# A recommendation tower on one core: two more tables looked up on TensorE in one unit, and two lookups moved between the gram steps

## The chip, the cores and the metric

The kernel runs on one core of a Trainium2 chip. The metric is device time in microseconds (us), the median of several executions. Engines are named PE (TensorE's matmuls), PEld (its weight loads), DVE (VectorE), ACT (ScalarE), POOL (GpSimd) and SP (SyncE, which here only starts transfers).

## The reference

For each of 2048 samples, 26 embedding rows of 128 numbers are looked up, the dense vector is put ahead of them, all 351 products of pairs of the 27 vectors are formed, and a tower of three layers follows:

```python
e = jnp.stack([tbl_0[ids[:, 0]], ..., tbl_25[ids[:, 25]]], axis=1)
combined = jnp.concatenate([dense_output[:, None, :], e], axis=1)        # 2048 x 27 x 128
interactions = jnp.einsum('bfd,bgd->bfg', combined, combined)
z = jnp.concatenate([dense_output, interactions[:, iu, ju]], axis=1)     # pairs f < g
h = jnp.concatenate([z, r_dense_output], axis=1)
h = jnp.maximum(h @ W_top1 + b_top1, 0.0)                                # 607 -> 512
h = jnp.maximum(h @ W_top2 + b_top2, 0.0)                                # 512 -> 256
y = h @ W_top3                                                           # 256 -> 1
```

All is float32. Fifteen tables have 1000 rows, five 1250, five 12500 and one 125000.

## The kernel before, in words

The batch goes in U = 8 **units** of 256 samples, each of two **tiles** t of 128. The instruction order of every engine is written out by hand, with semaphores between the engines, so no engine overtakes in its own list.

**Two ways to look up.** Sixteen tables are gathered: POOL starts one indirect DMA per tile and table, 32 in each unit (L337), into `emb[t]`. A group g of four tables is turned on PE (`turn(u, t, g)`, L685, four transposes into bank `tp[n % 2]`), and ACT copies it into `embT` (`turned`). POOL may gather group (t, g) of unit u+1 once PE has turned that of unit u. The other ten tables of 1000 rows lie in SBUF, each split into a high and a low part (`tab_hi`, `tab_lo`). DVE writes the one-hot matrix of a table and unit into `hot[n % 2]` (`make_hot`, 8 instructions, L378), PE multiplies (`look_up(v, k)`, 16 matmuls, L667) into `op[n % 2]`, and ACT copies the bank into `embT` (`looked_up(v, k)`).

**The unit on PE** (u from 1 to 6), in order: `grams(u,0,0)`, `turn(u,1,2)`, `layer_1(u-1,0)`, `grams(u,0,1)`, `turn(u,1,3)`, `layer_1(u-1,1)`, `grams(u,1,0)`, `layer_2(u-1)`, `grams(u,1,1)`, then the ten lookups of unit u+1 with six turns between them (`T_AFTER = {1: (0,0), 2: (0,1), 4: (0,2), 5: (0,3), 7: (1,0), 9: (1,1)}`: after lookup 1 comes group (0,0), and so on), then `layer_3(u-1)`. A gram step (L696) is 128 small matmuls; with b == 0 it first waits until ACT has evicted every lookup and turn that it reads:

```python
def grams(u, t, b):
    if b == 0:
        wait_of_parity(pe, tp_free, number(u, t, NG - 1))
        wait_of_parity(pe, op_free, (u + 1) * NX - 1)
    wait(pe, gp_free[b], u * TILES + t)
```

Unit 0 has no tower of a unit before it, and takes lookups (1,0) and (1,1) among its gram steps. Unit 7 has no lookups behind it.

**ACT** evicts in the same order: `gram_out` after each gram step, `hidden_1`, `hidden_2` for the tower, then the loop over k with `looked_up`, `turned`, the conversion of ids to float (`to_float`, L491) and, after k = 7, `cut_pairs(u)`, which needs the pairs read back from DRAM. Its list has all of unit u's `gram_out` ahead of `looked_up(u+1, 0)`. `look_up` k waits for the bank of lookup k-2 to be evicted and for its one-hot matrix, which DVE starts when lookup k-2 is done.

**SP** writes the gram of a unit to `scratch` in DRAM after its last `gram_out` (L253, L254), reads it back as rows of pairs (L183, 15 reads), and loads ids, dense vectors, and at the start the tables through four staging buffers (`load_table`, L223; ACT writes the high part, DVE the low part, `cut_table`), then the weights in six pieces. Ahead of pieces 0 and 1, `w3` and `b2` it waits for the low part of the last table (`tab_lo_done`), and ACT waits for `w3` and `b2` (`s_small`) before its first `gram_out`.

**The end.** In unit 7 only gram steps, two turns and the tower of unit 6 remain, then the pairs of the last unit go through DRAM while 54 transposes keep PE busy (L724), and the last tower runs.

Of the kernel before, what the change touches and what calls it, by code (L numbers as in the profile page):

```python
# [6 lines left out]
ONE_HOT = 10  # L7
STEP = 13


def dlrm_tower_kernel(nc, dense, ids, ids_hot, tables, tables_hot, w_top1, b_top1, w_top2, b_top2, w_top3, scratch, out):
# [10 lines left out]
    NX = len(tables_hot)  # L22
# [6 lines left out]
    GROUPS = [range(g, min(g + 4, NV)) for g in range(0, NV, 4)]  # L29
    NG = len(GROUPS)  # L30
# [28 lines left out]
    with ctx:  # L59
# [23 lines left out]
        pairs_hi = sb_("pairs_hi", [ZP + 1, ZC, N], fp32r)  # L83
        pairs_lo = sb_("pairs_lo", [ZP + 1, ZC, N], fp32r)
# [17 lines left out]
        STAGE_OF = [0, 1, 2, 3, 1, 0, 2, 3, 0, 3]  # L102
        EMB1_FREE = [max(k for k in range(NX) if STAGE_OF[k] == s) + 1 for s in (1, 1, 2, 2)]
# [3 lines left out]
        assert VC * D <= F * R and NX == len(STAGE_OF) and M2 * N == H1 and NV == 16  # L107
# [66 lines left out]

        def wait_of_parity(eng, semaphores, last):

            for b in range(2):
                wait(eng, semaphores[b], (last - b) // 2 + 1)
# [18 lines left out]

        T_AFTER = {1: (0, 0), 2: (0, 1), 4: (0, 2), 5: (0, 3), 7: (1, 0), 9: (1, 1)}
# [10 lines left out]
        def _(sp):  # L209
            def load_chunk(v, c):  # L210
                if v >= U:
                    return
                sp.wait_ge(hot_made, (v - 1) * NX + 2 * c + 2)
# [87 lines left out]
            for u in range(U):  # L301
                load_chunk(u + 2, 0)
# [12 lines left out]
                for c in range(1, NC):  # L315
                    load_chunk(u + 2, c)

        @block.gpsimd
        def _(pool):
# [7 lines left out]
            for u in range(U):  # L327
                for t in range(TILES):
                    for g, vectors in enumerate(GROUPS):
# [6 lines left out]
                        for f in vectors:  # L336
# [30 lines left out]
        def _(dve):  # L367
            def make_hot(v, k):
                n = v * NX + k
# [5 lines left out]
                dve.wait_ge(idx_float, v * NC + k // 2 + 1)  # L375
                ids_of = idx_hot[k // 2][0:VP, k % 2 * N:(k % 2 + 1) * N]
# [4 lines left out]
            def cut_table(k):  # L381
                dve.wait_ge(tab_hi_done, k + 1)
                nc.vector.tensor_tensor(flat(tab_lo[:, k, :, :]), stage[STAGE_OF[k]][0:VP, :],
                                        flat(tab_hi[:, k, :, :]).bitcast(fp32), ALU.subtract).then_inc(tab_lo_done, 1)
# [43 lines left out]
            def cut_pairs(u):  # L428
                dve.wait_ge(pairs_hi_done, u + 1)
                nc.vector.tensor_tensor(flat(pairs_lo[:, :, :]), flat(pairs[0:ZP + 1, :, :]),  # L430
                                        flat(pairs_hi[:, :, :]).bitcast(fp32), ALU.subtract).then_inc(pairs_cut, 1)
# [7 lines left out]
            for k in range(NX):  # L439
                cut_table(k)  # L440
                make_hot(0, k)
            make_hot(1, 0)
            make_hot(1, 1)
            dve.wait_ge(tab_lo_done, NX)
            nc.vector.memset(pairs[96:P, ZC - 1, :], 1.0).then_inc(s_ones, 1)
            for u in range(U):
# [14 lines left out]
                for k in range(NX):  # L461
                    if k + 2 < NX:
                        make_hot(u + 1, k + 2)
                    else:
                        make_hot(u + 2, k + 2 - NX)
# [8 lines left out]
                    if k == PAIRS_AFTER:  # L474
# [3 lines left out]
        def _(act):  # L478
# [3 lines left out]
            def to_float(v, c):  # L482
# [7 lines left out]
                act.wait_ge(s_idx_hot[c], 16 * (v + 1))  # L490
                nc.scalar.activation(ids_of, ids_of.bitcast(i32), ACT.Identity, bias=less_row[0:VP, :]).then_inc(idx_float, 1)  # L491

            def cut_table(k):
                s = STAGE_OF[k]
                act.wait_ge(s_stage[s], 32 * len([i for i in range(k + 1) if STAGE_OF[i] == s]))
                copy(flat(tab_hi[:, k, :, :]), stage[s][0:VP, :]).then_inc(tab_hi_done, 1)
# [9 lines left out]
            def looked_up(v, k):  # L506
                n = v * NX + k
                act.wait_ge(op_full[n % 2], n // 2 + 1)
                copy(embT[:, :, 0:P * F].rearrange("p t (b f) -> p t b f", f=F)[:, :, :, NV + 1 + k],
                     op[n % 2][:, 0:N].rearrange("p (t b) -> p t b", b=P)).then_inc(op_free[n % 2], 1)  # L510

            def turned(u, t, g):
                vectors = GROUPS[g]
# [19 lines left out]
            def cut_pairs(u):  # L533
# [3 lines left out]
                copy(flat(pairs_hi[:, :, :]), flat(pairs[0:ZP + 1, :, :])).then_inc(pairs_hi_done, 1)  # L537
# [44 lines left out]
            for k in range(NX + 2):  # L582
                if k < NX:
                    cut_table(k)
# [8 lines left out]
            for u in range(U):  # L593
# [25 lines left out]
                else:  # L619
                    to_float(1, 1)  # L620
# [14 lines left out]
                if u:  # L635
                    to_float(u + 1, 1)
                floats = FLOAT_AFTER if u else FLOAT_OF_1
                for k in range(NX):
                    looked_up(u + 1, k)
                    if k in T_AFTER:  # L640
                        turned(u + 1, *T_AFTER[k])
                    if k in floats:
                        to_float(u + 1, floats[k])
                    elif k == NX - 3:
                        to_float(u + 2, 0)
                    if u == 0 and k == 1:
                        cut_piece(5)
                    if k == PAIRS_AFTER:
                        cut_pairs(u)
                if u:  # L650
                    result(u - 1)
# [6 lines left out]
        def _(pe):  # L658
            def look_up(v, k):
                n = v * NX + k  # L660
# [4 lines left out]
                for c in range(VC):  # L665
                    for part_of in (tab_hi, tab_lo):
                        last = nc.tensor.matmul(op[n % 2][:, 0:N], part_of[:, k, c, :], hot[n % 2][:, c, :],  # L667
                                                start=(c == 0 and part_of is tab_hi),
                                                stop=(c == VC - 1 and part_of is tab_lo))
# [9 lines left out]
            def turn(u, t, g):  # L679
                vectors = GROUPS[g]  # L680
                n = number(u, t, g)
                pe.wait_ge(s_emb[t][g], (u + 1) * 16 * len(vectors))
# [5 lines left out]
            def grams(u, t, b):  # L688
                if b == 0:
                    wait_of_parity(pe, tp_free, number(u, t, NG - 1))  # L690
                    wait_of_parity(pe, op_free, (u + 1) * NX - 1)
# [104 lines left out]
            for u in range(U):  # L796
# [23 lines left out]
                if u:  # L820
                    layer_1(u - 1, 1)
                grams(u, 1, 0)
                if u:
                    layer_2(u - 1)
                else:
                    look_up(1, 1)
                grams(u, 1, 1)
                for k in range(NX):
                    if u or k > 1:
                        look_up(u + 1, k)  # L830
                    if k in T_AFTER:
                        turn(u + 1, *T_AFTER[k])
                if u:
                    layer_3(u - 1)
            last_tower()
# [65 lines left out]
```

## Time and profile before

| | us |
|---|---|
| median of 3 runs | 371.67 (369.67 to 373.4) |
| the profiled execution, its own time | 369.34 |
| its span, first to last instruction | 367.5 |
| PE busy / PEld busy | 333.6 (91%) / 317.2 (86%) |
| POOL busy | 255.3 (69%) |
| ACT busy / DVE busy | 213.3 (58%) / 192.0 (52%) |

Around the span lie 1.84 us. Busy time of POOL counts no issuing gap between two gathers, so that 69% is an engine without rest for most of the span. Matmuls overlap, so their durations are longer than the distance between two starts; the distances are what adds up.

### The profile page before, as it was taken

The page shows a single profiled execution, that of the slowest core. Times are in us where ns is not written, and L with a number is a line of the kernel's source. Part 1 is how long each engine was busy: PE and PEld are TensorE (multiplying, and loading weights), DVE is VectorE, ACT ScalarE, POOL GpSimd, SP SyncE. Part 2 cuts the span into 40 slices and gives each one's busy share as a digit, 9 for nine tenths or more (in the row PEclk, how much of TensorE's full clock was granted, in tenths as well). Part 3 has the DMA queues.
Part 4 walks back from the last instruction along what each step waited for, and adds up shares of the span by engine and source line. Part 5 has one row for each costly group of instructions (what it writes and reads, how often), then busy time and mean ns, then how long its engine had stood idle before and what let it go on. Part 6 is the DMA issues. An engine that isn't in the chain of part 4 may idle for free.

```text
span 367.5 us, 14538 instructions
## 1 busy us (share of the span) xinstructions
PE 333.6 (91%) x6331; PEld 317.2 (86%) x6331; DVE 192.0 (52%) x710; ACT 213.3 (58%) x304; POOL 255.3 (69%) x264
## 2 busy tenths in 40 slices
PE   3886767899999989998999999998999999998997
PEld 1876657898899979997999889997899889997996
DVE  5999453674168622873168523872178523850111
ACT  5696554675366734784476745774377644763422
POOL 6787777777777777777777777777777777773000
PEclk9999986999999999999999999999999999998999
DMA  7975752763256324552365325553265225411230
GB/s 219 250 183 161 217 158 53 265 174 93 75 202 150 109 73 148 153 165 82 74 211 161 102 64 184 136 152 84 68 214 157 84 61 191 108 50 40 90 99 1
DMA packets 34240, 48.36 MB, mean 132 GB/s; under 512 B 19770, under 2 KB 21690, under 8 KB 34177
## 3 DMA queue, kind: packets, MB, share of 16 engines
q1 hardware_dynamic: 25084, 30.53, 27.0%
q0 software_dynamic: 8192, 16.79, 18.1%
q8 instruction: 50, 0.82, 0.9%
q10 hardware_dynamic: 901, 0.11, 0.2%
q14 instruction: 13, 0.11, 0.1%
HBM read 36.91 MB, written 10.49 MB: 129 GB/s over the span
## 4 chain that ended last, share of the span: by engine, by line
PE 49%; POOL 31%; issue 12%; DMA 5%; DVE 2%; ACT 1%; POOLq 0%; SPq 0%
POOL emb L337 31%; PE op L667 20%; PE wp L676 12%; PE gp L696 8%; PE tp L685 4%; DMA emb<-in_tbl,idx 4%; PE gp L724 2%; DVE hot L378 1%; DMA more<-in_W_top 1%; DMA idx<-in_ids 1%; PE wp L778 0%; POOLq L59 0%; DVE w_lo L389 0%; PE op L709 0%; PE wp L748 0%
## 5 line engine op out<-in xcount | busy, mean ns | idle before, releaser
L337 POOL DMA_INDIRECT emb<-in_tbl,idx x256 | 254.4, 994 | 79.5 <-issue 76.5
L378 DVE TENSOR_SCALAR hot<-idx_hot 125x256 fp32r<-125x256 f32 x640 | 149.2, 305 | 68.1 <-PE op L667 56.4
L667 PE MATMUL op<-hot,tab_hi 125*128 125x256 f32 x640 | 164.9, 296 | 7.9 <-DVE hot L378 6.9
L667 PE MATMUL op<-hot,tab_lo 125*128 125x256 f32 x640 | 159.6, 287 | 0.0
L667 PEld LDWEIGHTS op<-hot,tab_hi 125*128 125x128 f32 x640 | 124.9, 195 | 10.4 <-DVE hot L378 8.5
L667 PEld LDWEIGHTS op<-hot,tab_lo 125*128 125x128 f32 x640 | 125.1, 196 | 0.0
L480 ACT ACTIVATE embT<-tp 128x512 f32<-128x512 f32 x64 | 82.6, 1291 | 8.8 <-PE tp L685 8.7
L480 ACT ACTIVATE embT<-op 128x256 f32<-128x256 f32 x80 | 55.8, 700 | 41.4 <-PE op L667 40.1
L696 PE MATMUL gp<-embT 128*32 128x27 f32 x4096 | 54.7, 196 | 8.5 <-issue 5.1
L696 PEld LDWEIGHTS gp<-embT 128*32 128x32 f32 x4096 | 45.8, 110 | 18.0 <-issue 13.1
L480 ACT ACTIVATE gram<-gp 128x432 f32<-128x432 f32 x32 | 30.1, 939 | 47.2 <-PE gp L696 47.2
L685 PE MATMUL tp<-ident,emb 128*128 128x128 f32 x256 | 39.7, 277 | 10.1 <-DMA emb<-in_tbl,idx 9.9
L400 DVE SCALAR_TENSOR_TENSOR h_lo<-wp,h_hi 128x512 fp32r<-128x512 f32 x14 | 9.7, 692 | 68.4 <-ACT h_hi L563 63.9
L685 PEld LDWEIGHTS tp<-ident,emb 128*128 128x128 f32 x256 | 28.9, 140 | 12.0 <-DMA emb<-in_tbl,idx 11.5
L491 ACT ACTIVATE idx_hot<-idx_hot,less_row 125x512 f32<-125x512 int32 x35 | 24.2, 691 | 0.0
L676 PE MATMUL wp<-pairs_hi,wz_hi 117*128 117x256 f32 (+1 forms) x84 | 24.1, 287 | 0.0
L676 PE MATMUL wp<-pairs_lo,wz_hi 117*128 117x256 f32 (+1 forms) x84 | 24.1, 287 | 0.0
L676 PE MATMUL wp<-pairs_hi,wz_lo 117*128 117x256 f32 (+1 forms) x84 | 24.1, 287 | 0.0
L563 ACT ACTIVATE h_hi<-wp 128x512 fp32r<-128x512 f32 x14 | 8.4, 598 | 20.3 <-PE wp L676 20.3
L676 PEld LDWEIGHTS wp<-pairs_lo,wz_hi 117*128 117x128 f32 (+1 forms) x84 | 16.6, 197 | 0.0
L676 PE MATMUL wp<-h_hi,w_hi 128*128 128x256 f32 x56 | 16.3, 291 | 0.2 <-DVE h_lo L400 0.2
L676 PEld LDWEIGHTS wp<-pairs_hi,wz_hi 117*128 117x128 f32 (+1 forms) x84 | 16.5, 196 | 0.0
(103 smaller groups left out, 269.8 us busy)
## 6 DMA issues: line engine op xcount, KB each, us to landing
idx_hot<-in_ids_hot SPq DMA_DIRECT2D x35, 256.0 KB
scratch<-gram SPq DMA_DIRECT2D x7, 864.0 KB
emb<-in_tbl,idx POOLq DMA_INDIRECT x256
scratch<-gram SPq DMA_DIRECT2D x7, 416.0 KB
spare<-scratch SPq DMA_DIRECT2D x77, 27.0 KB
emb<-in_tbl SPq DMA_DIRECT2D x4, 448.0 KB
gram<-in_tbl SPq DMA_DIRECT2D x3, 448.0 KB
spare<-in_tbl SPq DMA_DIRECT2D x3, 448.0 KB
```

The source lines that it names most:

```text
L337: nc.gpsimd.indirect_dma_start(emb[t][:, f, :], None, tables[f], bass.IndirectOffsetOnAxis(ap=idx[:, u * TILES + t, f:f + 1], axis=0),).th ...
L378: last = nc.vector.tensor_scalar(hot[n % 2][:, c, :], ids_of, float(c), None, ALU.is_equal)
L400: nc.vector.scalar_tensor_tensor(flat(h_lo[:, half, :]), wp[a][:, :], 0.0, flat(h_hi[:, half, :]).bitcast(fp32), ALU.max, ALU.subtract).th ...
L480: return nc.scalar.activation(dst, src, ACT.Copy)
L491: nc.scalar.activation(ids_of, ids_of.bitcast(i32), ACT.Identity, bias=less_row[0:VP, :]).then_inc(idx_float, 1)
L563: nc.scalar.activation(flat(h_hi[:, half, :]), wp[a][:, :], ACT.Relu).then_inc(h_hi_done, 1)
L667: last = nc.tensor.matmul(op[n % 2][:, 0:N], part_of[:, k, c, :], hot[n % 2][:, c, :], start=(c == 0 and part_of is tab_hi), stop=(c == VC ...
L676: last = nc.tensor.matmul(o, w, x, start=(i == 0), stop=(i == len(all_) - 1))
L685: last = nc.tensor.transpose(tp[n % 2][:, i * P:(i + 1) * P], emb[t][:, f, :], ident[:, :])
L696: last = nc.tensor.matmul(gp[b][32 * j:32 * j + 32, q * F:(q + 1) * F], embT[:, t, at:at + 32], embT[:, t, at:at + F], start=True, stop=True)
L724: nc.tensor.transpose(gp[i % 2][:, 0:P], ident[:, :], ident[:, :])
```

## The change

- In unit 1 twelve tables are looked up on PE: two of the five gathered tables of 1000 rows join the ten. Groups (0,3) and (1,3) of unit 1 then hold two vectors in place of four, and POOL starts 28 gathers for unit 1, not 32. The two tables are staged and cut as numbers 10 and 11 behind the ten others, into buffers that the tower needs only later (`h_hi`, `h_lo`; `pairs_hi`, `pairs_lo` and the new `rest_hi`, `rest_lo`). Their ids come by one more load into `idx_hot[0]`.
- `SP` and `ACT` wait for twelve low parts where they waited for ten, and `gram_out(0,0,0)` waits for them too, since table 10 is staged in `gram`.
- In units 1 to 6 `look_up(u+1, 0)` goes ahead of `grams(u,1,0)` and `look_up(u+1, 1)` ahead of `grams(u,1,1)`. After that step come `layer_3(u-1)`, `turn(u+1,0,0)`, `turn(u+1,0,1)`, and then lookups 2 to 9 with the other turns where they were. ACT's list keeps its order of evictions; `to_float(u+1, 1)` and `result(u-1)` move within it.
- In unit 0 `cut_pairs(0)` comes after the twelfth lookup.

```diff
         def _(pe):
...
-                if v == 0:
+                if v == 0 or k >= NX:
                     pe.wait_ge(tab_lo_done, k + 1)
...
                 turn(u, 1, 3)
                 if u:
                     layer_1(u - 1, 1)
+                    look_up(u + 1, 0)
                 grams(u, 1, 0)
                 if u:
                     layer_2(u - 1)
-                else:
-                    look_up(1, 1)
+                look_up(u + 1, 1)
                 grams(u, 1, 1)
-                for k in range(NX):
-                    if u or k > 1:
-                        look_up(u + 1, k)
-                    if k in T_AFTER:
-                        turn(u + 1, *T_AFTER[k])
                 if u:
                     layer_3(u - 1)
+                for k in range(look_ups(u + 1)):
+                    if k > 1:
+                        look_up(u + 1, k)
+                    if k in T_WITH:
+                        turn(u + 1, *T_WITH[k])
...
+        T_WITH = {0: (0, 0), 1: (0, 1), 4: (0, 2), 5: (0, 3), 7: (1, 0), 9: (1, 1)}
...
+        def look_ups(v):
+
+            return NT if v == MORE_UNIT else NX
...
+        def vectors_of(u, g):
+            return [f for f in GROUPS[g] if u != MORE_UNIT or f < NV - MORE]
...
+            def load_more_ids():
+                sp.wait_ge(hot_made, look_up_number(MORE_UNIT, 1) + 1)
+                sp.dma_start(idx_hot[0][:, :].bitcast(i32), ids_more.to_broadcast([P, 2 * N])).then_inc(s_idx_hot[0], 16)
...
-            for k in range(4, NX):
+            for k in range(4, NT):
                 load_table(k)
             load_chunk(1, 0)
             load_piece(2)
-            sp.wait_ge(tab_lo_done, NX)
+            sp.wait_ge(tab_lo_done, NT)
...
             def gram_out(u, t, b):
-                if u and t == 0 and b == 0:
-
-                    act.wait_ge(s_scratch, u * 32)
+                if t == 0 and b == 0:
+                    act.wait_ge(tab_lo_done, NT)
+                    wait(act, s_scratch, u * 32)
```

## Rows read from the trace of the kernel before

**Rows 1.** POOL's gathers: count, durations (ns), and idle time ended by PE (us, times).

```profile
L337 POOL DMA_INDIRECT emb<-in_tbl,idx x256: 940/947/1602, 3.2 to 334.4; - x128
...
  PE tp L685: 1.2, 4
```

**Rows 2.** Waits of PE from 85 to 340 us: releaser, us in total, times, longest.

```profile
PE tp L685 <- DMA emb<-in_tbl,idx: 5.9, 5, 1.7
PE gp L696 <- issue: 1.9, 3, 1.1
```

**Rows 3.** Timeline of PE, first and last of these five: start, us, instruction, idle before.

```profile
132.37 0.66 PE L685 MATMUL tp<-ident,emb 128*128 128x128 f32 x4 [1.10 <-DMA emb<-in_tbl,idx]
...
333.18 0.66 PE L685 MATMUL tp<-ident,emb 128*128 128x128 f32 x4 [1.68 <-DMA emb<-in_tbl,idx]
```

**Rows 4.** Chain of work that ended last, the two halves of layer 1 in unit 7.

```profile
333.84 4.37 PE wp L676 x24
...
340.01 2.84 PE wp L676 x24
```

**Rows 5.** Busy time by stretch: PE, PEld, DVE, ACT, POOL, then PEclk, DMA share, GB/s.

```profile
247.50:288.50 41.00, 39.59 (x789) 38.04 (x791) 21.47 (x85) 24.73 (x36) 31.25 (x33) 1.00 0.44 130
...
333.60:338.20 4.60, 4.60 (x33) 4.46 (x34) 0.00 (x0) 1.19 (x1) 1.43 (x2) 0.63 0.17 44
```

**Rows 6.** Timeline of PE: lookups and turns of unit 5, then a unit's last turn and layer 3.

```profile
205.16 0.60 PE L685 MATMUL tp<-ident,emb 128*128 128x128 f32 x4
205.60 0.95 PE L778 MATMUL wp<-w,spare 128*128 128x1 f32 x8
206.48 0.31 PE L696 MATMUL gp<-embT 128*32 128x27 f32 x13
...
224.35 0.39 PE L667 MATMUL op<-hot,tab_hi 125*128 125x256 f32 x1
...
228.29 0.60 PE L685 MATMUL tp<-ident,emb 128*128 128x128 f32 x4
228.65 0.36 PE L667 MATMUL op<-hot,tab_hi 125*128 125x256 f32 x1
```

**Rows 7.** Timeline of PE, then ACT, where unit 1 begins, with no layer 3 ahead.

```profile
82.62 0.60 PE L685 MATMUL tp<-ident,emb 128*128 128x128 f32 x4
83.78 0.41 PE L696 MATMUL gp<-embT 128*32 128x27 f32 x27 [0.56 <-ACT embT L480]
...
82.82 0.68 ACT L480 ACTIVATE embT<-op 128x256 f32<-128x256 f32 x1 [0.51 <-PE op L667]
```

**Rows 8.** Timeline of ACT behind the last gram step of unit 4.

```profile
224.79 0.96 ACT L480 ACTIVATE gram<-gp 128x432 f32<-128x432 f32 x1 [1.37 <-PE gp L696]
225.54 0.68 ACT L491 ACTIVATE idx_hot<-idx_hot,less_row 125x512 f32<-125x512 int32 x1
```

**Rows 9.** Timeline of DVE, a one-hot matrix in unit 1.

```profile
112.56 1.96 DVE L378 TENSOR_SCALAR hot<-idx_hot 125x256 fp32r<-125x256 f32 x8 [0.30 <-PE op L667]
```

**Rows 10.** Timeline of SP's queue at the start, and landing time of `b2` (us, last number).

```profile
28.72 0.76 SPq L223 DMA_DIRECT2D spare<-in_tbl  x2
...
35.45 0.73 SPq L230 DMA_DIRECT2D spare<-in_W_top  x2
...
b<-in_b_top SPq DMA_DIRECT2D x1, 1.0 KB, 3.6
```

**Rows 11.** Timeline of ACT at the start.

```profile
33.10 1.06 ACT L480 ACTIVATE tab_hi<-spare 125x1024 fp32r<-125x1024 f32 x1 [1.42 <-DMA spare<-in_tbl]
...
42.50 0.92 ACT L480 ACTIVATE gram<-gp 128x432 f32<-128x432 f32 x1 [0.62 <-PE gp L696]
...
48.23 1.22 ACT L480 ACTIVATE embT<-tp 128x512 f32<-128x512 f32 x1 [3.87 <-PE tp L685]
```

**Rows 12.** Timeline of SP's queue, then ACT: unit 4's pairs read back, and cut.

```profile
230.70 5.57 SPq L183 DMA_DIRECT2D spare<-scratch  x15
...
244.34 0.83 ACT L480 ACTIVATE pairs_hi<-spare 118x768 fp32r<-118x768 f32 x1
```

More of the change, by code:

```diff
@@ L7, with dlrm_tower_kernel @@
 ONE_HOT = 10
+MORE = 2
 STEP = 13
-def dlrm_tower_kernel(nc, dense, ids, ids_hot, tables, tables_hot, w_top1, b_top1, w_top2, b_top2, w_top3, scratch, out):
+def dlrm_tower_kernel(nc, dense, ids, ids_hot, ids_more, tables, tables_hot, w_top1, b_top1, w_top2, b_top2, w_top3, scratch, out):
     fp32 = mybir.dt.float32
@@ L301, in _ @@
             for u in range(U):
-                load_chunk(u + 2, 0)
+                if u == 0:
+                    load_more_ids()
+                else:
+                    load_chunk(u + 2, 0)
                 if u + 1 == U:
@@ L314, in _ @@
                 read_pairs(u)
-                for c in range(1, NC):
+                for c in list(range(1, NC)) + ([] if u else [0]):
                     load_chunk(u + 2, c)
@@ L328, in _ @@
                 for t in range(TILES):
-                    for g, vectors in enumerate(GROUPS):
+                    for g in range(NG):
                         if u:
@@ L473, in _ @@
                         cut_piece(5)
-                    if k == PAIRS_AFTER:
+                    if k == (PAIRS_AFTER if u else NT - 3):
                         cut_pairs(u)
@@ L495, in cut_table @@
                 act.wait_ge(s_stage[s], 32 * len([i for i in range(k + 1) if STAGE_OF[i] == s]))
-                copy(flat(tab_hi[:, k, :, :]), stage[s][0:VP, :]).then_inc(tab_hi_done, 1)
+                for chunks, hi, _ in table_parts(k):
+                    last = copy(hi, stage[s][0:VP, chunks.start * D:chunks.stop * D])
+                last.then_inc(tab_hi_done, 1)
             def cut_piece(i):
@@ L634, in _ @@
                 gram_out(u, 1, 1)
-                if u:
-                    to_float(u + 1, 1)
                 floats = FLOAT_AFTER if u else FLOAT_OF_1
-                for k in range(NX):
+                for k in range(look_ups(u + 1)):
                     looked_up(u + 1, k)
@@ L641, in _ @@
                         turned(u + 1, *T_AFTER[k])
+                    if u and k == 2:
+                        result(u - 1)
                     if k in floats:
@@ L659, in look_up @@
             def look_up(v, k):
-                n = v * NX + k
+                n = look_up_number(v, k)
                 pe.wait_ge(hot_made, n + 1)
                 wait(pe, op_free[n % 2], (n - 2) // 2 + 1)
-                if v == 0:
+                if v == 0 or k >= NX:
                     pe.wait_ge(tab_lo_done, k + 1)
[L665 to L669, printed above, removed]
+                for chunks, hi, lo in table_parts(k):
+                    for c in range(chunks.start, chunks.stop):
+                        at = (c - chunks.start) * D
+                        for part in (hi, lo):
+                            last = nc.tensor.matmul(op[n % 2][:, 0:N], part[:, at:at + D], hot[n % 2][:, c, :],
+                                                    start=(c == 0 and part is hi), stop=(c == VC - 1 and part is lo))
                 last.then_inc(op_full[n % 2], 1)
@@ L861 @@
     one_hot = sorted(by_size[:ONE_HOT])
-    gathered = [i for i in range(n_tables) if i not in one_hot]
+    more = sorted(by_size[ONE_HOT:ONE_HOT + MORE])
+    gathered = [i for i in range(n_tables) if i not in one_hot and i not in more] + more
     order = [0] + [i + 1 for i in gathered + one_hot]
@@ L882 @@
     ids_hot = ids_rows[:, one_hot].reshape(-1, unit, ONE_HOT).transpose(0, 2, 1).reshape(-1, ONE_HOT * unit)
+    ids_more = ids_rows[unit:2 * unit, more].T.reshape(1, -1)
     ids_of = ids_rows[:, gathered].reshape(-1, TILE, len(gathered)).transpose(1, 0, 2).reshape(TILE, -1)
@@ L888 @@
     hot = feed("ids_hot", ids_hot)
+    hot_more = feed("ids_more", ids_more)
     tables = [feed(f"tbl_{i}", np.asarray(inputs[f"tbl_{i}"])) for i in gathered]
-    tables_hot = [feed(f"tbl_{i}", np.asarray(inputs[f"tbl_{i}"])) for i in one_hot]
+    table_of = dict(zip(gathered, tables))
+    tables_hot = [feed(f"tbl_{i}", np.asarray(inputs[f"tbl_{i}"])) for i in one_hot] + [table_of[i] for i in more]
     w1 = feed("W_top1", w_top1)
@@ L896 @@
     out = nc.dram_tensor("out_y", (TILE, dense.shape[1] // TILE), mybir.dt.float32, kind="ExternalOutput").ap()
-    dlrm_tower_kernel(nc, dense, ids, hot, tables, tables_hot, w1, b1, w2, b2, w3, scratch, out)
+    dlrm_tower_kernel(nc, dense, ids, hot, hot_more, tables, tables_hot, w1, b1, w2, b2, w3, scratch, out)
     r = run_bass_kernel_spmd(nc, [arrays], core_ids=[0])
```

105 lines of the change are left out of this document (68 added, 37 removed).

## The prediction

> **What bounds the kernel now.** I read the waits first, then the timelines of PE and POOL side by side, and the chain of waits last. POOL has no rest: 256 gathers start between 3.2 and 334.4 us, one every (334.4 - 3.2) / 255 = 1.30 us, and in the whole run it waits for PE four times, 1.2 us in all [rows 1]. PE has almost none either: from 85 to 340 us it waits 5.9 us in five places for gathered rows, and 1.9 us for nothing that the profile shows, inside gram steps [rows 2]. The first of the five waits comes at 132.37 us, the last, 1.68 us, in unit 7 [rows 3]. A unit takes 41.0 us, and PE is busy 39.6 of it [rows 5]; POOL needs 32 x 1.30 = 41.6 on the mean. So the two run neck and neck: POOL sets the pace, and PE's own work is 5.9 us short of it over the last six units. What POOL is given back counts only as far as PE can follow; whatever PE gets on top counts in full once those 5.9 us are used up. That is the question here, since the change moves work from the one to the other and rearranges PE's list.
>
> The last wait has a second price. It is followed by a stretch in which the granted clock was 0.63 on the mean, between the full level of 2.4 GHz and the lower of 1.2 [rows 5], and the half of layer 1 in it took 4.37 us on the chain where the next half took 2.84 [rows 4]. That is 1.5 us lost.
>
> **Part by part, POOL.** Four gathers fewer: 4 x 1.30 = 5.2 us. POOL then ends 5.2 us earlier, and no gather can hold PE before PE is itself 5.2 us faster at unit 7 than now. The converse wait, POOL for a turn of the unit before, stays slack: POOL starts unit 6 at about 334.4 - 63 x 1.30 = 252.5 us, and the turn that it needs, (5,0,0), was issued at 228.29 [rows 1, 6]: 24 us of slack, of which POOL's lead and a later PE take some 12.
>
> **PE's added work.** A pair of lookups takes 228.29 - 224.35 = 3.94 us from start to start [rows 6], so lookups 10 and 11 of unit 1 add 3.9. Of the turns, two groups lose two of four transposes; a turn between lookups costs 228.65 - 228.29 = 0.36 us, 0.44 with the slower start behind it [rows 6], so half of two turns takes off 0.4. The new places of lookups 0 and 1 start one more run of large matmuls in each unit, about 0.1 us each time, 0.6 for six units.
>
> **PE's new waits** are the larger part. Take 0 as the time at which PE leaves `grams(u,1,1)`, the 224.35 of [rows 6].
>
> (1) End of the lookups. `grams(u+1,0,0)` needs the eviction of lookup 9. Now the last turn (0.44) and layer 3 (206.48 - 205.60 = 0.88) lie between, and hide it [rows 6]. With layer 3 moved ahead only the turn is left. Unit 1 has no layer 3 today, and shows this case: from the turn at 82.62 to the gram step at 83.78 are 1.16 us, of which 0.44 are the turn, so 0.72 are a wait, and ACT's eviction ran until 83.50 [rows 7]. Units 2 to 7 get it new: 6 x 0.72 = 4.3 us.
>
> (2) Start of the lookups. Lookup 2 now comes at 0.88 (layer 3) + 0.36 + 0.44 (two turns) = 1.7. It needs the bank of lookup 0, which ACT evicts behind the last `gram_out`: that starts at 0.44, the next instruction 0.75 behind it, at 1.19 [rows 8], the eviction takes 0.7 [rows 7] and PE follows 0.2 later, at 2.1. Wait 0.4, in six units 2.4 us.
>
> (3) The one-hot matrix of lookup 4. DVE starts it when lookup 2 is done, 0.2 us after PE has gone on, and needs 1.96 [rows 9]; PE has only lookup 3 (1.96) to do in between, where today a turn of 0.36 helps. It comes some 0.36 late, against 0.13 today by the pairs of lookups there, 1.4 us in six units.
>
> The bounds: (1) is at least the 0.56 that the row itself calls a wait, 3.4 in all. (2) and (3) can be nothing if ACT's and DVE's hand-over are quicker by some tenths than I take them, and 5 together if slower. I see no gain beneath zero in them, since PE waits for neither today.
>
> **The start.** Table 11 is staged in `spare` behind table 9. Table 9's load was started at 28.72 [rows 10] and ACT cut it at 33.10 [rows 11], 4.4 us later. SP gets past the low part of table 9 at 35.45 [rows 10]. So table 11 lands about 39.7, ACT and DVE are through with it at 42.1, and behind that wait on SP are queued pieces 0 and 1, `w3` and `b2`, now started from 35.45, then from 42.1. `b2` takes 3.6 to land [rows 10], so ACT may pass `s_small` at 42.1 + 0.73 + 0.8 + 3.6 = about 47 and evict gram step (0,0,0) then, 4.5 later than the 42.50 of [rows 11]. Who waits for that: ACT's next turn stood at 48.23 behind 3.87 us of idling [rows 11]; with two weight cuts of 0.6 ahead it comes at about 49.2. Lookup 9 of unit 0 is evicted 1.2 us later too, behind the cut of table 11. I take 1.0 us. It could be 0, and at most the whole 4.5. PE is unbound by POOL after it, so it counts.
>
> **What comes back.** The waits for gathers, 5.9 us [rows 2]; the lower clock behind the last, 1.5 [rows 4, 5]; and of the unexplained pauses two lie in gram steps that now follow a lookup, about 1.3 of 1.9 [rows 2].
>
> **Sum.** Costs 3.9 - 0.4 + 0.6 + 4.3 + 2.4 + 1.4 + 1.0 = 13.2. Gains 5.9 + 1.5 + 1.3 = 8.7. Net +4.5 us: the profiled execution's own 369.34 would become 373.8, and the median of the runs, 2.3 above that execution, 371.67 + 4.5 = 376.2. Then POOL ends some 10 us ahead of PE's need, and PE alone sets the end. With (1) at its lower bound, (2) and (3) near nothing it is +0.5, with the start at 3 us and (2) and (3) at 5 it is +8.
>
> The rest is hidden. The twelve-table cuts lie on ACT and DVE, which idle in the first 40 us; conversions of ids are ACT work between evictions, 0.7 us each; POOL waits for nobody.
>
> **Rivals.**
>
> *PE has the room.* If lookups 0 and 1 between the gram steps let DVE and ACT run ahead as they are meant to, so that (1) to (3) do not show (the eviction would have to end 0.7 us sooner), the sum is 13.2 - 8.1 - 8.7 = -3.6, or 368.0; at the very best POOL's 5.2 and the clock's 1.5 come back, 365.0. For it: PE's waits of today are all small, and it gains time in the gram steps. Against it: the wait in [rows 7] is this very sequence. The Trainium skill, "Trainium Kernel Development and Optimization", section "Reading a trace", says that the busy share of matmuls misleads, and that of weight loads tells how much room TensorE has; that share is 86%, so by that rule 50 us are free, and the 3.5 us of lookups would vanish in them: this rival. The row of a unit speaks against it: weight loads are busy 38.0 of 41.0 us [rows 5] and PE's waits in it are below 1.5.
>
> *The start slips.* One more table in the chain load, cut, free, load, ahead of SP's weights: if the weight pieces then come 4.5 us late and the tower of unit 0 with them, +3.5 on top of the sum, 379.7. It decides from the point where ACT has no idle time left in front of turn (0,1,2): there are 3.87 us [rows 11]. The queue is already full of loads then.
>
> *ACT waits for the pairs.* The reads of a unit's pairs are all started by 230.70 + 5.57 = 236.27, at 11.9 on the scale above, and the cut stands at 244.34, at 20.0 [rows 12]. In the new order it comes earlier by the two lookups (3.9) less layer 3 and the waits (1.5): at 17.6. With 3.6 us to land, as `b2` [rows 10], the pairs are there at 15.5. Only 2.1 us are left. If landing takes longer than that allows, ACT stops in front of lookups 8 and 9, their evictions hold the next gram step, and each microsecond is paid six times: one us late is +6, 382. This is the slower end, with its own place; today's slack is 4.5 us.
>
> *The change isn't effective at all* can't be: fewer gathers are in the list whatever else happens.
>
> **Chances.** About 1% (3.7 us) is what a measurement of this kernel can tell from no change. The forecast, 372 to 380, has 0.53, of which 0.22 lie within 1% and 0.31 above. PE has the room: 0.25, of which 0.17 faster by over 1%. The start slips: 0.13, nearly all slower. ACT waits for the pairs: 0.06. The remainder, 0.03, is no change. Faster 0.17, within 1% 0.34, slower 0.49. The range leaves out the pairs and the best third of the room: 367.0 to 380.0. The forecast's own range is 372.2 to 379.7.
>
> **What would show it.** Right: no wait of PE for `emb<-in_tbl` behind unit 1; one wait of about 0.6 us for ACT's `embT` before the first gram step of each of units 2 to 7, and one of 0.4 at lookup 2; a unit of 41.3 to 41.6 us; the last gather started near 329 us, with PE in unit 6's lookups; no stretch at the lower clock behind 300 us; layer 1 twice 2.9 us in unit 7. First gram step of unit 1 at about 88.7 instead of 83.78. Wrong: units of 40.5 us or less (the waits are not there), a wait of ACT for `spare<-scratch` in units 1 to 6 (the pairs), first gram step of unit 1 behind 91 (the start), or a new stretch at the lower clock between gram steps.

## The result, and the profile after

Four runs of the changed kernel gave a median of 380.97 us (377.87 to 385.85), four of the kernel before beside them 371.5. The ratio is 1.0217 [1.0157, 1.0278]; on the 371.67 of the forecast that is 379.7 us (377.5 to 382.0), within the range of 367.0 to 380.0 by 0.3 us and 3.5 us above the 376.2 forecast. So it is 2.2% slower, where 1.2% was forecast: the sign was right, the size about half. Some executions of every kernel run as a whole over 1.5% longer than its fastest; the ratios leave them out, and experiments 3 and 11, whose profiled execution was one of them, have no row in the table of stages. The changed kernel was profiled at 379.81 us, with a span of 378.0. A second set of six runs, taken later, gave 1.0199 [1.0136, 1.0263].

The page of the changed kernel: busy time and share of each engine, the two lines of slices that matter, a DMA queue, and the chain by engine.

```profile
span 378.0 us, 14625 instructions
PE 340.5 (90%) x6359; PEld 322.9 (85%) x6359; DVE 195.7 (52%) x729; ACT 214.1 (57%) x310; POOL 253.9 (67%) x260
POOL 6787777777777777777777777777777777710000
PEclk9989965999999999998999999999999999998999
q8 instruction: 50, 0.82, 0.9%
PE 70%; POOL 9%; issue 7%; ACT 7%; DVE 4%; DMA 3%; SPq 0%; DVEq 0%
```

POOL stops four slices before the end, PE runs through: PE now sets the end, as forecast. Its weight loads are busy 85%. The Trainium skill, "Trainium Kernel Development and Optimization", section "Performance Expectations", under "Reading a trace", takes that share as a good measure of how close a kernel is to its limit. By that measure 55 us of the run are free. In the rows of a unit it is 92% (37.92 of 41.00 us, with matmuls busy 39.97), so only some 18 of the 55 lie in the six units; the others lie at the start and the end:

```profile
217.90:258.90 41.00, 39.97 (x784) 37.92 (x785) 21.45 (x86) 24.45 (x36) 31.26 (x32) 1.00 0.47 130
344.40:347.80 3.40, 3.40 (x17) 3.40 (x18) 0.00 (x0) 0.00 (x0) 0.00 (x0) 0.50 0.02 5
```

(Busy time by stretch, columns as in [rows 5]. The second row is half of layer 1 in unit 7, at a granted clock of 0.50: the lower level, 1.2 GHz.)

The waits of PE from 85 to 340 us (releaser, us in total, times, longest), answering to [rows 2], then the gathers, answering to [rows 1]:

```profile
PE gp L753 <- ACT embT L528: 3.6, 6, 1.0
PE gp L753 <- issue: 3.5, 2, 1.8
PE op L725 <- DVE hot L423: 0.4, 2, 0.2
L382 POOL DMA_INDIRECT emb<-in_tbl,idx x252: 940/947/2357, 3.2 to 331.9; - x126
```

The 5.9 us for gathered rows are gone. In their place stands one wait per unit for ACT's eviction ahead of the first gram step: 1.0 us in unit 1, 0.53 in each of the others. The timeline of PE in units 4 to 7 shows both kinds of wait and the new run of lookups:

```profile
216.75 0.60 PE L742 MATMUL tp<-ident,emb 128*128 128x128 f32 x4
217.89 1.82 PE L753 MATMUL gp<-embT 128*32 128x27 f32 x128 [0.53 <-ACT embT L528]
...
239.63 0.63 PE L742 MATMUL tp<-ident,emb 128*128 128x128 f32 x4
...
240.73 0.36 PE L725 MATMUL op<-hot,tab_hi 125*128 125x256 f32 x1
...
244.39 0.28 PE L725 MATMUL op<-hot,tab_hi 125*128 125x256 f32 x1
...
244.85 0.39 PE L725 MATMUL op<-hot,tab_hi 125*128 125x256 f32 x1
...
340.53 1.28 PE L753 MATMUL gp<-embT 128*32 128x27 f32 x128 [0.53 <-ACT embT L528]
341.74 0.66 PE L742 MATMUL tp<-ident,emb 128*128 128x128 f32 x4
342.16 0.37 PE L733 MATMUL wp<-dense_hi,wd_hi 128*128 128x256 f32 x1
344.27 0.49 PE L733 MATMUL wp<-dense_lo,wd_hi 128*128 128x256 f32 x1 [1.74 <-issue]
```

Layer 3 and two turns (from 239.63) are followed at 240.73 by lookup 2, with no wait on record. Lookup 4 starts at 244.85, some 0.3 us late. At 342.16 PE stops for 1.74 us for nothing that the profile shows; behind it comes the row at clock 0.50 above.

### The profile page after: what moved, and what is told of

Its sections match the earlier page's. It is cut to its first block, busy times and chain, and to the rows that moved or that the text cites. A ratio compares the mean times of both kernels' runs of the same rounds, so it can differ in the third digit from the quotient of the medians.

```text
span 378.0 us, 14625 instructions
## 1 busy us (share of the span) xinstructions
PE 340.5 (90%) x6359; PEld 322.9 (85%) x6359; DVE 195.7 (52%) x729; ACT 214.1 (57%) x310; POOL 253.9 (67%) x260
## 4 chain that ended last, share of the span: by engine, by line
PE 70%; POOL 9%; issue 7%; ACT 7%; DVE 4%; DMA 3%; SPq 0%; DVEq 0%
PE op L725 31%; PE wp L733 17%; PE gp L753 13%; POOL emb L382 9%; PE tp L742 5%; ACT embT L528 4%; DVE hot L423 3%; DMA emb<-in_tbl,idx 2%; PE gp L781 2%; ACT gram L528 1%; DMA more<-in_W_top 1%; ACT idx_hot L539 1%; DMA idx<-in_ids 1%; PE wp L835 1%; DVE w_lo L436 0%
## 5 line engine op out<-in xcount | busy, mean ns | idle before, releaser
L423 DVE TENSOR_SCALAR hot<-idx_hot 125x256 fp32r<-125x256 f32 x656 | 151.8, 303 | 71.1 <-PE op L725 68.3
L528 ACT ACTIVATE embT<-tp 128x512 f32<-128x512 f32 x64 | 81.6, 1275 | 3.0 <-PE tp L742 2.8
L753 PE MATMUL gp<-embT 128*32 128x27 f32 x4096 | 54.1, 198 | 13.7 <-issue 6.5
L733 PEld LDWEIGHTS wp<-pairs_hi,wz_lo 117*128 117x128 f32 (+1 forms) x84 | 16.6, 198 | 0.0
```

The lines of the kernel that those rows point to most:

```text
L423: last = nc.vector.tensor_scalar(hot[n % 2][:, c, :], ids_of, float(c), None, ALU.is_equal)
L528: return nc.scalar.activation(dst, src, ACT.Copy)
L733: last = nc.tensor.matmul(o, w, x, start=(i == 0), stop=(i == len(all_) - 1))
L753: last = nc.tensor.matmul(gp[b][32 * j:32 * j + 32, q * F:(q + 1) * F], embT[:, t, at:at + 32], embT[:, t, at:at + F], start=True, stop=True)
```

## The experiments

The expectations call their theories by letters and say what each stands for. Experiments 1 and 2 split the change in two.

**1. The order alone.** Ten tables, ids and waits as before, with PE's and ACT's lists in the new order. Of each edit the part in PE's list is shown; ACT's `result(u-1)` moves along with layer 3, and here `to_float(u+1, 1)` moves too.

```diff
 (from the kernel before)
                 if u:
                     layer_1(u - 1, 1)
+                    look_up(u + 1, 0)
                 grams(u, 1, 0)
...
+                look_up(u + 1, 1)
                 grams(u, 1, 1)
+                if u:
+                    layer_3(u - 1)
                 for k in range(NX):
-                    if u or k > 1:
+                    if k > 1:
                         look_up(u + 1, k)
```

> The kernel before with the new order of PE and ACT alone, ten tables in every unit. Theory A (the new waits are the cost, and they first fill the time that PE spent waiting for gathers): PE's unit grows by about 0.9 us, 5.4 over units 1 to 6, the 5.9 us of waits for gathered rows nearly vanish, the gram steps that begin units 2 to 7 each wait 0.5 for ACT, and the time stays within 1% of before, 0.998 to 1.008. Theory B (the order by itself makes the loss): 1.012 or more. Theory C (the place of the 16 KB instruction packets decides): on top of A, pauses of 1 to 2 us at stream positions 193 past a multiple of 256, as many as fall at the end of a gram step, 2 to 5 of them.

374.01 us, ratio 1.0012 [0.9964, 1.006]: no change that can be told, as theory A has it. The waits of PE from 88 to 342 us:

```profile
PE gp L694 <- issue: 3.6, 2, 2.0
PE gp L694 <- ACT embT L481: 3.2, 6, 0.5
```

The waits for ACT are there in full, and none for gathered rows is left: with ten tables the new waits take the place of the old ones.

**2. The tables alone.** Twelve tables in unit 1, PE's later list as before: the diff of experiment 1 taken back from the changed kernel. In ACT's list `to_float(u+1, 1)` alone stays at its new place.

> The changed kernel with the old order of PE (lookups 0 and 1 and layer 3 behind the gram steps), twelve tables in unit 1. Theory A (both parts are needed for the loss, as each alone is paid out of the waits for gathers): 3.5 us of lookups and 3.4 at the start against 5.9 + 1.5 that come back, so 0.995 to 1.008 of before. Theory B (the added table costs its whole 7 us wherever it stands): 1.017 to 1.022. The first gram step of unit 1 stands at about 91 us in either, as in the changed kernel.

375.51 us, ratio 1.0042 [0.9992, 1.0093]: no change that can be told, theory A again. Neither part alone makes the 2%.

**3. Layer 3 back behind the lookups**, in the changed kernel.

```diff
                 grams(u, 1, 1)
-                if u:
-                    layer_3(u - 1)
                 for k in range(look_ups(u + 1)):
...
                         turn(u + 1, *T_WITH[k])
+                if u:
+                    layer_3(u - 1)
```

> The changed kernel with layer 3 back behind the last lookup. Theory A (layer 3 hides one wait for ACT only, and moving it back opens the other): the 0.53 us ahead of the first gram step go, but lookup 2 then waits about 1 us for the eviction of lookup 0, so 0 to 3 us more than the changed kernel, 1.02 to 1.03 of before. Theory B (moving layer 3 was the mistake): 3 us less than the changed kernel, 1.012 to 1.015 of before.

382.09 us, ratio 1.0161 [1.0069, 1.0253]. That interval reaches over both theories, so the waits decide. The waits of PE from 85 to 340 us:

```profile
PE op L725 <- ACT embT L528: 5.4, 6, 0.9
PE gp L753 <- issue: 3.5, 2, 2.3
PE gp L753 <- ACT embT L528: 1.0, 1, 1.0
PE op L725 <- DVE hot L423: 0.7, 3, 0.3
```

The wait before the gram step is gone from units 2 to 7, as the sum has it. In its place each unit waits 0.9 us at lookup 2. One layer 3 of 0.88 us can cover one hand-over of ACT's, at either end. That is theory A.

**4. The small loads ahead of the table pieces**, in the changed kernel.

```diff
-            sp.wait_ge(tab_lo_done, NT)
-            load_piece(0)
-            load_piece(1)
             sp.dma_start(w3[:, :], w_top3).then_inc(s_small, 16)
             sp.dma_start(b2[:, :], b_top2).then_inc(s_small, 16)
             for c in range(1, NC):
                 load_chunk(1, c)
+            sp.wait_ge(tab_lo_done, NT)
+            load_piece(0)
+            load_piece(1)
```

> The changed kernel with w3, b2 and the ids of unit 1 loaded ahead of the wait for the twelfth table, only weight pieces 0 and 1 behind it. Theory A (the start is late since those loads came late and met the last gathers of unit 0): turn (0,1,3), which waited 2.1 us for its rows and came at 53.5, comes 1.5 to 3 us earlier, and the first gram step of unit 1 at 88 to 89.5 instead of 91.1; 1.01 to 1.016 of before. Theory B (the loads are not what holds it, the added table itself is): first gram step at 90.5 to 91.5, 1.02 to 1.025.

379.45 us, ratio 1.0133 [1.0078, 1.0188], first gram step of unit 1 at 91.03 where the changed kernel had 91.11. The ratio lies where theory A had it and the gram step where theory B had it. ACT's first eviction of a gram step waited for `b2` in the changed kernel, as forecast:

```profile
48.50 0.92 ACT L528 ACTIVATE gram<-gp 128x432 f32<-128x432 f32 x1 [4.38 <-DMA b<-in_b_top]
```

Here it started at 45.09 without that wait, and PE reached unit 1 no earlier. So the wait that the start's term was argued from is real, but in this profile it is not what makes PE late. It is one profile of each kernel, and whether the ratio below that of the changed kernel (1.0217 and 1.0199, measured at other times) is a gain isn't shown.

**The pauses.** In these traces every long stop of PE between 95 and 352 us for nothing that the profile shows stands at the same place of a grid. If all of PE's instructions (weight loads, matmuls and the waits on semaphores between them) are numbered by their start, it follows number 193, 449, 705 and so on, every 256. Queue q8 carries 0.82 MB in 50 packets, 16 KB each. Theory C is that PE runs out of its list there when 256 instructions have gone by too fast, in the small matmuls of a gram step. Four kernels put small matmuls ahead of PE's list, which shifts the grid against the work by twice their number:

```diff
+            for i in range(48):
+                nc.tensor.matmul(gp[1][0:32, 0:F], ident[:, 0:32], ident[:, 0:F], start=True, stop=True)
             pe.wait_ge(s_ones_row, 2)
```

**5, 6, 7.** 48 of them in the kernel before, in the changed kernel, and in that of experiment 2.

> The kernel before with 48 tiny matmuls (the gram form, into a bank that is overwritten later) at the head of PE's list, where PE idles; the result is the same. They shift the rest of PE's list by 96 instructions against the 16 KB packets of 256. Theory C (a pause comes where a packet's end falls in the last matmuls of a gram step): counted from the trace of before, with this shift no packet ends there between 100 and 350 us; the pauses of 1.3, 0.8, 0.5 and 0.4 us at 100, 137, 208 and 302 us go. The kernel is bound by gathers there, so only a part is won: 0.99 to 0.999. Theory D (the pauses are chance or belong to the place in the program): they stay at the same gram steps; 0.998 to 1.004.

> The changed kernel with the same 48 tiny matmuls. Theory C: the three pauses of 1.7 to 2.1 us (gram steps (2,0,1), (3,0,0), unit 7) go, and new ones can only come at 92, 126, 191 and 320 us of the old trace, where a packet then ends within or right behind a gram step, each at a position 193 past a multiple of 256 of the new list. If these are milder, 2 to 6 us less than the changed kernel, 1.005 to 1.018. Theory D: pauses at the old gram steps, 1.02.

> Twelve tables in unit 1, the old order of PE, and the 48 tiny matmuls. Theory C: without them this kernel lost 1.9, 1.8, 1.6, 1.5, 0.9 and 0.6 us in pauses between 95 and 345 us; with them one packet end is left near a gram step's end (at 93 us). 4 to 7 us less than without, so 0.985 to 0.995 of before, faster than either kernel. Theory D: 1.004 as without.

Ratios 1.001 [0.9968, 1.0053], 1.0117 [1.0041, 1.0193] and 0.9975 [0.9923, 1.0028]. The first is theory D's, the second theory C's with an interval that reaches almost to the other's 1.02, the third lies between the two. In the profile of experiment 7 the pauses of units 1 to 6 still took 7.4 us, against 6.8 in that of experiment 2, so its time owes nothing to them.

**8.** 20 of them in the changed kernel.

> The changed kernel with 20 tiny matmuls, a shift of 40 instructions; one look for the places of the pauses. Theory C: pauses only at positions 193 past a multiple of 256, now at other points of the program: those of gram steps (2,0,1), (3,0,0) and of unit 7 gone, candidates at 98, 133 and 232 us of the old trace. Theory D: the old ones.

376.11 us in one run. That looked like a gain of 5 us, so it was timed beside the kernel that it came from.

**9, 10.** The changed kernel again with nothing altered, and experiment 8 timed.

> The changed kernel with nothing altered, on the same chip and in the same call as the two below, so that their times can be set against it and not only against the kernel before. Every theory expects its first ratio again, 1.016 to 1.028. Theory C (TensorE pauses where 256 instructions of its list run out in the last small matmuls of a gram step): in the profile the pauses lie at the numbers of the list where they lay in the first one (1217, 4033, 5313, 11713), each up to 2.1 us, since the list is the same; theory D (the pauses are chance events of an execution) expects other numbers.

> The changed kernel with 20 small matmuls (40 instructions) ahead of all of TensorE's work, whose results are overwritten; its one look earlier gave 376.1 us, now it is timed. Theory C: the list's boundaries fall elsewhere in the gram steps, the pauses come at the numbers of the look (2241, 8897, 10177), two or three long ones in place of four: 1 to 4 us less than the unpadded kernel beside it, a ratio to the kernel before of 1.008 to 1.018. Theory D: the shift does nothing, the two agree within 0.3%.

380.15 us, ratio 1.0199 [1.0136, 1.0263], and 380.5 us, 1.0191 [1.0123, 1.0259]. On one chip this shift does nothing that can be told. On the place theory C was right. The timeline of PE, first of the changed kernel in its first profile, then in its second, then with 20 matmuls ahead:

```profile
137.85 0.64 PE L753 MATMUL gp<-embT 128*32 128x27 f32 x49
140.15 0.27 PE L753 MATMUL gp<-embT 128*32 128x27 f32 x9 [1.66 <-issue]
...
174.31 1.36 PE L753 MATMUL gp<-embT 128*32 128x27 f32 x111
177.50 0.33 PE L753 MATMUL gp<-embT 128*32 128x27 f32 x8 [1.83 <-issue]
```

```profile
144.16 0.27 PE L753 MATMUL gp<-embT 128*32 128x27 f32 x9 [1.92 <-issue]
...
178.09 1.52 PE L753 MATMUL gp<-embT 128*32 128x27 f32 x128 [0.54 <-ACT embT L528]
...
345.50 0.38 PE L733 MATMUL wp<-dense_lo,wd_hi 128*128 128x256 f32 x1 [1.49 <-issue]
```

```profile
138.13 2.08 PE L753 MATMUL gp<-embT 128*32 128x27 f32 x128
...
174.19 1.77 PE L753 MATMUL gp<-embT 128*32 128x27 f32 x128 [0.54 <-ACT embT L528]
...
301.86 0.32 PE L753 MATMUL gp<-embT 128*32 128x27 f32 x5 [1.99 <-issue]
```

The same program stops nine matmuls before the end of the same gram step in both profiles (140.15 and 144.16). The step at 178.09 has no stop where it had one of 1.83 us at 177.50. With the list shifted neither step stops (138.13 and 174.19), and steps of units 5 and 6 do. So the grid says where PE can stop, and each execution decides whether it does. Over all fourteen profiles there are 52 stops without a releaser between 95 and 352 us with over 0.6 us from one start to the next. All 52 follow a number of the grid, in the shifted lists too, and each ended 1.2 to 1.6 us after a packet of q8 had landed. On the size theory C was wrong: from the first gram step of unit 1 to that of unit 7 the pauses of over 0.3 us take 3.0, 5.9 and 5.5 us in three profiles of the kernel before, and 2.5 to 5.7, mean 3.9, in six of the changed one.

**11. A candidate**: twelve tables, the old order, the early loads of experiment 4, and 76 small matmuls.

> A candidate: twelve tables in unit 1, the order of TensorE's and ScalarE's work in the later units as in the kernel before, weights and biases of layer 3 and the ids of unit 1 loaded ahead of the table pieces, and 76 small matmuls (152 instructions) ahead of TensorE's work, a shift at which the fewest boundaries of the list fall at the end of a gram step of units 1 to 7 (worked out from the instruction list of the kernel with twelve tables alone). Theory C: at most three pauses over 0.5 us between 85 and 352 us, 369 to 372 us, ratio 0.990 to 1.000. Theory D: as with the other shift and the later loads, ratio 0.998 to 1.004.

377.56 us, ratio 1.0064 [1.001, 1.0118], with six pauses over 0.5 us from 85 to 352 us, where at most three were expected. Picking the shift from the list of another kernel did not work. No kernel of this study is measurably faster than the kernel before; the nearest is experiment 7, 0.9975, within its uncertainty.

**12. The kernel before again**, for a second profile of it.

> The kernel before with nothing altered, for a second profile of it. Theory S (the loss is made before the first gram step of unit 1, by two more tables there; ten profiles with twelve tables have that step at 88.7 to 94.9 us, mean 91.5, three with ten tables at 82.2 to 87.1, mean 84.4): the step starts at 82 to 87 us. Theory N (the three were early by chance): at 88 us or later. From there to the first gram step of unit 7, 246 to 250 us by either, with pauses of TensorE in it at other places of the list than in kernels with a shifted list.

374.43 us in one run. The first gram step of unit 1 started at 86.48 us, inside the expected 82 to 87. Its waits of PE from 85 to 340 us:

```profile
PE gp L696 <- issue: 3.8, 4, 1.6
PE tp L685 <- DMA emb<-in_tbl,idx: 2.2, 2, 1.6
PE wp L676 <- issue: 1.0, 1, 1.0
```

## Where the time went

The starts of the first gram steps of units 0, 1 and 7 cut each profile into stages. Twelve profiles, in us:

```
kernel                       to unit 0  unit 0  units 1-6  unit 7 on   span
before                            40.3    43.5      245.8       37.9  367.5
before, again (12)                43.2    43.3      249.9       36.2  372.6
before, shifted list (5)          42.7    39.5      249.6       37.1  369.0
order alone (1)                   44.0    43.1      249.6       35.5  372.2
tables alone (2)                  44.1    47.8      248.0       35.6  375.5
tables alone, shifted (7)         44.0    45.6      246.4       35.8  371.8
changed                           42.8    48.3      249.4       37.5  378.0
changed, again (9)                47.3    47.6      247.2       35.7  377.7
changed, early loads (4)          42.9    48.2      250.0       36.0  377.0
changed, shifted by 96 (6)        43.8    47.3      248.4       35.4  375.0
changed, shifted by 40 (8)        43.8    45.2      250.0       35.3  374.3
changed, shifted by 40 (10)       45.2    43.5      255.4       35.0  379.1
```

Between the three of the kernel before and the six of the changed one the means differ by +6.8 us up to unit 1, +1.6 in units 1 to 6, and -1.3 from unit 7 on: +7.1, which agrees with the ratios (2.0 to 2.2% are 7.4 to 8.1 us). The forecast, put into the same stages, was +4.5 (3.9 - 0.4 + 1.0), +3.2 (0.6 + 4.3 + 2.4 + 1.4 - 4.2 - 1.3) and -3.2 (-1.7 - 1.5): of the 5.9 us of waits for gathered rows, the last 1.7 stand in unit 7 [rows 3]. **By these means two stages make the miss, the start with 2.3 us and the end with 1.9; units 1 to 6 took 1.6 less than forecast.** Single executions spread by 4 to 6 us at the start, and two standard errors of that difference are 3 us, so 2.3 alone is not clear of the spread.

The tables account for the start: the two profiles with tables alone reach unit 1 at 91.9 and 89.6 us, like the changed kernel, and the order alone at 87.1, near the kernel before (82.2 to 86.5).

The order makes the units longer. With the waits for gathered rows and the pauses taken off, and without the units in which the clock fell, a unit took 39.7 us in the old order (mean of 24, the same with ten and with twelve tables) and 40.7 in the new (mean of 36). That is 1.07 us a unit, 6.4 in six, or 5.7 with ten tables alone.

Why the parts don't add lies in the waits. With ten tables in the old order PE waits 5.9, 2.2 and 3.9 us for gathered rows up to 352 us in three profiles, a mean of 4.0. In this time added work costs nothing, and it can be filled once. The tables cost 6.0 at the start (the means of all twelve profiles), the order 6.4 behind it. Alone they leave 2.0 and 1.7 us over, where the runs have 1.6 (-0.9 with the shifted list) and 0.4, with intervals up to 3.5 and 2.2. Together they leave 6.0 + 6.4 - 4.0 = 8.4, where the runs have 7.4 and 8.1. This account is worked out from means of few profiles. What stands in the traces is that the waits for gathered rows are gone in every kernel with either part.

## Why the prediction was right or wrong

**Right: what bounds it.** PE has no wait for gathered rows behind unit 1, PE sets the end, and the last gather started at 331.9 (forecast 329, in unit 6's lookups) [rows 1]. ACT never waited for `spare<-scratch` between 85 and 340 us, so the pairs were in time.

**Right: the wait ahead of the gram step (1).** From the last turn of a unit to the gram step are 217.89 - 216.75 = 1.14 us, where 0.44 lay between that turn and layer 3 [rows 6]. That is 0.7 us in each of six units, 4.2 where the forecast had 4.3. The profile calls only 0.53 of it a wait, because it counts from the end that it models for the turn.

**Right in kind, too large: lookup 2 (2), lookup 4 (3), and the new run starts.** From the first of the two turns to lookup 2 are 1.10 us (239.63 to 240.73), where the forecast had 0.80 and a wait of 0.4: 0.3 of the 0.4 is there, though the profile records no wait. Lookup 4 is 0.3 us late at 244.85, and was 0.2 late before, so 0.1 of the 0.23. A run of lookups behind layer 1 or 2 starts 0.1 us later, as forecast, but the layer ahead of it ends as much earlier (2.91 and 2.85 to 2.94 us to the next start, where 3.00 and 2.94 stood before). With (1), the forecast had 1.45 us for a unit and the units took 1.07: 6.4 in six, not 8.7. A unit without a pause took 40.6 to 41.2 us, not the 41.3 to 41.6 forecast.

**Wrong size: the gains in units 1 to 6.** The waits for gathered rows were read from one execution [rows 2, 3]. In these six units it had 4.2 us of them, the second profile 2.2 and that of experiment 5 3.5: a mean of 3.3. In the second profile PE stopped longer at the grid, 5.9 us against 3.0, and so reached POOL's rows later. The two costs stand in for each other, because POOL paces those units. The 1.3 us credited to the unexplained pauses had no ground: they are bound to the grid, not to the code ahead of a gram step. Their means are 4.8 and 3.9 us, 0.9 less in the changed kernel, and single profiles differ by more. Costs too high by 2.3 and gains too high by 1.3 account for 1.0 of the 1.6 us by which these units fell short of the forecast.

**Failed: the gain at the end.** The steps are "the waits for gathers, 5.9 us" and "the lower clock behind the last, 1.5". Both parts that fall into unit 7 hung on one wait in one execution, at 333.18 [rows 3 to 5]. The second profile of the kernel before has no wait for gathers there and no stretch at the lower clock, and its stage took 36.2 us where the first took 37.9. So 1.3 us came back in the mean, not 3.2. In the changed kernel's first profile nothing came back: the pause at 342.16 was followed by the row at clock 0.50, and the stage took 37.5 us. The other five took 35.0 to 36.0. One of the signs of being wrong did show: in the first profile, and in those of experiments 4, 8 and 10, the clock fell to 0.50 between gram steps, at 177.2, 177.2, 298.7 and 301.4 us, each time at a pause of the grid. The kernel before has it too, at 216.1 in its second profile, so it is not new with the change.

**Failed: the start.** The steps are "lookups 10 and 11 of unit 1 add 3.9" and "I take 1.0 us". Unit 0 took 4.4 us more by the means of all ten-table and all twelve-table profiles of the table (42.3 and 46.7). All of it lies behind its last gram step: from there to the first gram step of unit 1 are 21.8 to 22.1 us with ten tables and 26.0 to 28.5 with twelve, 4.6 more in the mean, or 4.3 without experiment 6, in which the clock fell there. In that stretch PE waits 3.2 us for ACT and DVE with ten tables and 4.0 with twelve. Lookup 11 stands directly ahead of the gram step, so PE waits 0.97 us for its eviction in all eight profiles, against 0 to 0.56 before. The two lookups were priced as PE's work alone, and these 0.8 us of waits were left out. The stretch of unit 0's gram steps took no longer in the mean (20.3 us with ten tables, 20.1 with twelve). It spread from 17.4 to 22.3, by and large the longer the more of the lower clock fell into unit 0 (3.4 to 13.7 us of it), which is much of the spread at the start.

Up to the first gram step of unit 0 the means are 42.6 and 44.2: +1.7. The 1.0 was taken for loads and for the cut of table 11 together. The cut shows, in the changed kernel's first profile:

```profile
40.91 0.84 ACT L528 ACTIVATE pairs_hi<-spare 125x768 fp32r<-125x768 f32 x1 [2.31 <-DMA spare<-in_tbl]
41.97 0.66 ACT L528 ACTIVATE embT<-op 128x256 f32<-128x256 f32 x1
42.77 1.88 PE L753 MATMUL gp<-embT 128*32 128x27 f32 x128 [1.01 <-ACT embT L528]
```

ACT waits for table 11 (`pairs_hi`), lookup 9 is evicted behind that cut, and PE waits for the eviction. PE's wait there is 0.9 us in the mean of the eight, 0.3 in that of the four. The loads don't show in it, by experiment 4. What the rest of the 1.7 is stays open. The first gram step of unit 1 was forecast at 88.7 from the 83.78 of one profile. The four profiles with ten tables have a mean of 84.9, the eight with twelve one of 90.9: by all twelve the start costs 6.0, not 4.5.

**Luck.** The sum missed by 3.5 us, and the measured time lies at the very end of the forecast's own range, 379.7. Costs that were too high in the units covered part of what was missing at the start and the end. The lower bound of the sum was off too: with (1) at 3.4, (2) and (3) at nothing its own terms give -0.2, not +0.5.

The rival "the start slips", 379.7, came nearest to the time, but not by its mechanism. Its 4.5 us hung on the weight pieces and small loads behind the last table. With the small loads taken out of that queue the first gram step of unit 1 stayed at 91.03, and no run moved the weight pieces. The rival "PE has the room" is out: the wait for ACT that it denied is in every profile with the changed order.

## What to carry to other kernels

A wait read from one execution of a kernel in which two engines run neck and neck is one draw: a second profile of the same kernel moved it from 5.9 to 2.2 us, and its start by 2.7. Take two or three profiles, cut them into stages at the same instructions, and compare the means. When one cover (here layer 3's 0.88 us) hides a hand-over, moving it only moves the wait, unless a second cover is found. Time in which an engine waits can be filled once: two changes that each fit into it can be free alone and cost their whole sum together. And a single run that shows a gain of 1% (experiment 8) has to be timed beside its parent before it is believed.

## What the runs showed of the hardware

TensorE's list seems to come in 16 KB pieces (q8: 50 packets, 0.82 MB, and 51 in every kernel with matmuls put ahead of the list), and the long stops of PE without a releaser look like waits for the next piece, though no run took the pieces away: 52 of 52 stood on a grid of 256 instructions and ended 1.2 to 1.6 us after a packet's landing. They come where 256 instructions pass in some 1.6 to 4.5 us, most of them matmuls and weight loads of gram steps, last up to 2.5 us, and differ from one execution to the next at the same number (0.00 and 2.02 us at number 5313 of the changed kernel). They cost 2.5 to 6 us over six units in either kernel. Shifting the grid moved them and did not lessen them measurably. A stretch at the lower clock began at or right behind 10 of the 52, as at 344.40; none followed the stop that ended at 345.50 in the second profile.
